# Preactivation convolution layer on 8 cores: the even sums of sample 1 on VectorE, with new engine orders

## The edit

The two halves of sample 1 join the list of those whose even sums VectorE adds. `gacc.1.0` and `gacc.1.1` leave TensorE's list, `gaccd.1.0` and `gaccd.1.1` join VectorE's. The lists of all engines and the tenants of the three PSUM units are made anew; the rest of the program is the same. The number of zero matmuls changes at some places of TensorE's list, as shown. The core of the diff:

```diff
-GE_ON_DVE = [(0, 0), (0, 1), (7, 0), (7, 1)]
+GE_ON_DVE = [(0, 0), (0, 1), (1, 0), (1, 1), (7, 0), (7, 1)]
...
 UNITS (a: first units of the list; the rest likewise handed out anew)
-        w.0.0 w.1.1 w.2.1 s.0.0 o.0.0 w.4.1 s.1.1 w.5.1 w.6.0 w.6.1 w.7.0 s.3.1 s.4.1 s.5.1 s.6.1 s.7.1
+        w.0.1 w.3.0 s.0.1 s.1.0 o.1.0 s.2.1 s.3.0 s.4.0 s.5.0 o.5.0 s.6.1 s.7.1
...
 PE
-        fillh.18 mean.0 var.0 fillh.6 wide.0.0 bias.0 fillh.2 mean.1 wide.0.1 var.1 wide.1.0 bias.1 fillh.2
-        mean.2 wide.1.1 var.2 heads.0 rowmax.0 behindw.2.0.1 bias.2 wide.2.0 sums.0 wide.2.1 wide.3.0 wide.3.1
-        fills.4.3 mean.3 erow.0.0 var.3 heads.1 behindw.2.3.0 erow.0.1 rowmax.1 wide.4.0 sums.1 urow.0.0
-        fillv.6.4 bias.3 resp.0.0 urow.0.1 proj.0.0 erow.1.0 heads.2 resp.0.1 rowmax.2 proj.0.1 sums.2
-        wide.4.1 gacc.1.0 wide.5.0 heads.3 urow.1.0 erow.1.1 rowmax.3 fills.2.4 erow.2.0 resp.1.0 gacc.1.1
+        fillh.18 mean.0 fillh.2 var.0 fillh.2 wide.0.0 bias.0 fillh.2 mean.1 wide.0.1 var.1 wide.1.0 bias.1
+        fillh.4 mean.2 wide.1.1 var.2 heads.0 rowmax.0 behindw.2.0.1 bias.2 wide.2.0 sums.0 fills.2.3 wide.2.1
+        fills.2.3 wide.3.0 wide.3.1 mean.3 erow.0.0 var.3 heads.1 erow.0.1 rowmax.1 fillv.2.4 wide.4.0
+        fillv.2.4 sums.1 bias.3 urow.0.0 resp.0.0 urow.0.1 proj.0.0 erow.1.0 heads.2 resp.0.1 rowmax.2
+        proj.0.1 sums.2 wide.4.1 wide.5.0 urow.1.0 heads.3 erow.1.1 rowmax.3 erow.2.0 resp.1.0 proj.1.0 sums.3
...
 DVE
-        stats.0 stats.1 mr.0 stats.2 cum.0.0 stats.3 cum.0.1 mr.1 stats.4 ratio.0.0 ratio.0.1 cum.1.0 max.0
+        stats.0 mr.0 stats.1 stats.2 cum.0.0 stats.3 cum.0.1 mr.1 stats.4 ratio.0.0 ratio.0.1 cum.1.0 max.0
...
-        gaccd.0.1 ratio.2 lnu.1 final.0.0 ao.1.0 ae.1.0 max.2 hot.2 cum.4.0 maxh.2 ebias.2 scan.1.0 final.0.1
-        d.2 ratio.3 lnu.2 cum.4.1 max.3 hot.3 ao.1.1 maxh.3 ae.1.1 ebias.3 scan.1.1 ao.2.0 ae.2.0 scan.2.0
+        gaccd.0.1 ratio.2 lnu.1 final.0.0 ao.1.0 ae.1.0 max.2 hot.2 cum.4.0 maxh.2 ebias.2 scan.1.0 gaccd.1.0
+        final.0.1 d.2 ratio.3 lnu.2 cum.4.1 max.3 hot.3 ae.1.1 ao.1.1 maxh.3 scan.1.1 ebias.3 ae.2.0 ao.2.0
+        gaccd.1.1 scan.2.0 cum.5.0 final.1.0 d.3 ratio.4 ae.2.1 ao.2.1 lnu.3 scan.2.1 cum.5.1 max.4 final.1.1
```

More of the change, by code:

```diff
@@ L56 @@
     "a": """
-        w.0.0 w.1.1 w.2.1 s.0.0 o.0.0 w.4.1 s.1.1 w.5.1 w.6.0 w.6.1 w.7.0 s.3.1 s.4.1 s.5.1 s.6.1 s.7.1
+        w.0.1 w.3.0 s.0.1 s.1.0 o.1.0 s.2.1 s.3.0 s.4.0 s.5.0 o.5.0 s.6.1 s.7.1
     """,
     "b": """
-        w.0.1 w.3.0 s.0.1 s.1.0 o.1.0 s.2.1 s.3.0 s.4.0 s.5.0 s.6.0 o.6.0 o.6.1 o.7.1
+        w.0.0 w.1.0 w.2.0 w.3.1 w.4.0 w.4.1 s.1.1 w.5.1 w.6.0 w.6.1 w.7.0 s.3.1 s.4.1 s.5.1 o.5.1 s.7.0 o.7.0
     """,
     "c": """
-        w.1.0 w.2.0 w.3.1 w.4.0 o.0.1 w.5.0 s.2.0 o.1.1 o.2.0 o.2.1 w.7.1 o.3.0 o.3.1 o.4.0 o.4.1 o.5.0 o.5.1
-        s.7.0 o.7.0
+        w.1.1 w.2.1 s.0.0 o.0.0 o.0.1 w.5.0 s.2.0 o.1.1 o.2.0 o.2.1 w.7.1 o.3.0 o.3.1 o.4.0 o.4.1 s.6.0 o.6.0
+        o.6.1 o.7.1
     """,
@@ L75 @@
[L75 to L79, removed]
@@ L80 @@
-        erow.6.0 urow.5.1 rowmax.7 proj.5.0 gacc.6.0 sums.7 erow.6.1 urow.6.0 proj.5.1 gacc.6.1 erow.7.0
-        urow.6.1 proj.6.0 fills.2.4 erow.7.1 urow.7.0 fills.2.4 proj.6.1 urow.7.1 proj.7.0 projq.7.1.1
-        projq.7.1.0
+        fillh.18 mean.0 fillh.2 var.0 fillh.2 wide.0.0 bias.0 fillh.2 mean.1 wide.0.1 var.1 wide.1.0 bias.1
+        fillh.4 mean.2 wide.1.1 var.2 heads.0 rowmax.0 behindw.2.0.1 bias.2 wide.2.0 sums.0 fills.2.3 wide.2.1
+        fills.2.3 wide.3.0 wide.3.1 mean.3 erow.0.0 var.3 heads.1 erow.0.1 rowmax.1 fillv.2.4 wide.4.0
@@ new lines @@
+        fillv.2.4 sums.1 bias.3 urow.0.0 resp.0.0 urow.0.1 proj.0.0 erow.1.0 heads.2 resp.0.1 rowmax.2
+        proj.0.1 sums.2 wide.4.1 wide.5.0 urow.1.0 heads.3 erow.1.1 rowmax.3 erow.2.0 resp.1.0 proj.1.0 sums.3
+        gacc.2.0 urow.1.1 fills.2.4 erow.2.1 urow.2.0 wide.5.1 resp.1.1 heads.4 proj.1.1 gacc.2.1 wide.6.0
+        rowmax.4 resp.2.0 urow.2.1 proj.2.0 wide.6.1 erow.3.0 sums.4 resp.2.1 wide.7.0 proj.2.1 gacc.3.0
+        heads.5 erow.3.1 urow.3.0 wide.7.1 fills.2.4 rowmax.5 erow.4.0 gacc.3.1 resp.3.0 sums.5 urow.3.1
@@ L83 @@
+        proj.3.0 gacc.4.0 erow.4.1 heads.6 resp.3.1 urow.4.0 proj.3.1 erow.5.0 rowmax.6 gacc.4.1 resp.4.0
+        urow.4.1 proj.4.0 sums.6 erow.5.1 gacc.5.0 resp.4.1 urow.5.0 proj.4.1 gacc.5.1 heads.7 erow.6.0
+        urow.5.1 rowmax.7 proj.5.0 gacc.6.0 sums.7 erow.6.1 urow.6.0 proj.5.1 gacc.6.1 erow.7.0 urow.6.1
+        proj.6.0 fills.2.4 erow.7.1 urow.7.0 fills.2.4 proj.6.1 urow.7.1 proj.7.0 projq.7.1.1 projq.7.1.0
     """,
@@ L85 @@
         devsq.0 rstd.0 scalewa.0 biasw.0 sq.0.0 devsq.1 cw.0.0 sq.0.1 rstd.1 scalewa.1 lnc.0.0 expc.0.0
[L86 to L95, removed]
+        biasw.1 lnc.0.1 expc.0.1 devsq.2 sq.1.0 sq.1.1 cw.0.1 rstd.2 cw.1.0 biasw.2 exph.0 cw.1.1 cw.2.0 chs.0
+        sq.2.0 lnc.1 expc.1 cw.2.1 sq.2.1 lnd.0 devsq.3 cw.3.0 sq.3.0 rstd.3 sq.3.1 cw.3.1 lno.0.0 lne.0.0
+        exph.1 lnc.2 chs.1 expg.0.0 expc.2 lno.0.1 lne.0.1 lnd.1 biasw.3 sq.4.0 expg.0.1 cw.4.0 lnc.3 expc.3
+        exph.2 lno.1.0 chs.2 lne.1.0 lnd.2 sq.4.1 cw.4.1 cw.5.0 sq.5.0 expg.1.0 lnc.4 exph.3 expc.4 lno.1.1
+        lne.1.1 chs.3 lno.2.0 lne.2.0 expg.1.1 expg.2.0 lnd.3 lnc.5.0 sq.5.1 lno.2.1 cw.5.1 expc.5.0 lnc.5.1
+        lne.2.1 cw.6.0 sq.6.0 exph.4 expg.2.1 expc.5.1 cw.6.1 sq.6.1 chs.4 lnc.6.0 lno.3.0 lnd.4 cw.7.0 sq.7.0
+        lne.3.0 lnc.6.1 expc.6.0 expg.3.0 cw.7.1 sq.7.1 exph.5 lne.3.1 lno.3.1 expc.6.1 chs.5 expg.3.1 lnd.5
+        lno.4.0 lnc.7.0 expc.7.0 lne.4.0 expg.4.0 lnc.7.1 lno.4.1 lne.4.1 exph.6 expg.4.1 expc.7.1 chs.6
+        lno.5.0 lne.5.0 lnd.6 expg.5.0 res.5.0 lno.5.1 lne.5.1 expg.5.1 exph.7 res.5.1 lno.6.0 lne.6.0 chs.7
+        expg.6.0 lnd.7 res.6.0 lno.6.1 lne.6.1 expg.6.1 lno.7.0 lne.7.0 res.6.1 expg.7.0 lno.7.1 lne.7.1
         res.7.0 expq.7.1.1 expq.7.1.0 res.7.1
@@ L98 @@
     "DVE": """
-        stats.0 stats.1 mr.0 stats.2 cum.0.0 stats.3 cum.0.1 mr.1 stats.4 ratio.0.0 ratio.0.1 cum.1.0 max.0
+        stats.0 mr.0 stats.1 stats.2 cum.0.0 stats.3 cum.0.1 mr.1 stats.4 ratio.0.0 ratio.0.1 cum.1.0 max.0
         hot.0 cum.1.1 maxh.0 mr.2 ebias.0 stats.5 stats.6 d.0 cum.2.0 stats.7 ratio.1 lnu.0 cum.2.1 ae.0.0
-        ao.0.0 max.1 hot.1 scan.0.0 maxh.1 gaccd.0.0 ebias.1 cum.3.0 cum.3.1 mr.3 ae.0.1 ao.0.1 d.1 scan.0.1
-        gaccd.0.1 ratio.2 lnu.1 final.0.0 ao.1.0 ae.1.0 max.2 hot.2 cum.4.0 maxh.2 ebias.2 scan.1.0 final.0.1
@@ L103 @@
-        d.2 ratio.3 lnu.2 cum.4.1 max.3 hot.3 ao.1.1 maxh.3 ae.1.1 ebias.3 scan.1.1 ao.2.0 ae.2.0 scan.2.0
[L104 to L111, removed]
+        ao.0.0 max.1 mr.3 hot.1 scan.0.0 maxh.1 gaccd.0.0 ebias.1 cum.3.0 cum.3.1 ae.0.1 ao.0.1 d.1 scan.0.1
+        gaccd.0.1 ratio.2 lnu.1 final.0.0 ao.1.0 ae.1.0 max.2 hot.2 cum.4.0 maxh.2 ebias.2 scan.1.0 gaccd.1.0
@@ new lines @@
+        final.0.1 d.2 ratio.3 lnu.2 cum.4.1 max.3 hot.3 ae.1.1 ao.1.1 maxh.3 scan.1.1 ebias.3 ae.2.0 ao.2.0
+        gaccd.1.1 scan.2.0 cum.5.0 final.1.0 d.3 ratio.4 ae.2.1 ao.2.1 lnu.3 scan.2.1 cum.5.1 max.4 final.1.1
+        hot.4 maxh.4 ebias.4 ratio.5.0 cum.6.0 final.2.0 ae.3.0 ao.3.0 scan.3.0 d.4 cum.6.1 ratio.5.1 lnu.4
+        final.2.1 cum.7.0 max.5 hot.5 ae.3.1 ao.3.1 scan.3.1 maxh.5 ebias.5 ae.4.0 ao.4.0 scan.4.0 ratio.6.0
+        d.5 ratio.6.1 lnu.5 final.3.0 ae.4.1 ao.4.1 max.6 hot.6 cum.7.1 scan.4.1 final.3.1 maxh.6 ebias.6
@@ L112 @@
+        ao.5.0 ae.5.0 ratio.7.0 scan.5.0 final.4.0 ao.5.1 ae.5.1 d.6 scan.5.1 lnu.6 ratio.7.1 final.4.1 max.7
+        hot.7 ae.6.0 ao.6.0 maxh.7 ebias.7 scan.6.0 final.5.0 ae.6.1 ao.6.1 d.7 scan.6.1 lnu.7 final.5.1
+        ae.7.0 ao.7.0 scan.7.0 gaccd.7.0 final.6.0 ao.7.1 ae.7.1 scan.7.1 gaccd.7.1 y.7.0 final.6.1 yq.7.1.1
+        yq.7.1.0 final.7.0 finalq.7.1.1 finalq.7.1.0
     """,
     "POOL": """
-        even.0.0 rstd1.0 biaso.0 rstd1.1 even.0.1 const.0 scalewa.2 even.1.0 erest.0 elo.0 even.1.1 minus.0
@@ L115 @@
[L115 to L119, removed]
@@ L120 @@
-        y.4.1 urest.6 ulo.6 y.5.0 minus.7 erest.7 elo.7 y.5.1 y.6.0 urest.7 ulo.7 y.6.1
+        even.0.0 biaso.0 rstd1.0 rstd1.1 even.0.1 const.0 scalewa.2 scalewa.3 even.1.0 even.1.1 erest.0
+        biaso.1 rstd1.2 elo.0 minus.0 even.2.0 diag.0 diag.1 urest.0 ulo.0 even.2.1 scalewa.4 scalewa.5
+        even.3.0 minus.1 erest.1 elo.1 y.0.0 even.3.1 y.0.1 urest.1 ulo.1 even.4.0 erest.2 minus.2 elo.2
+        urest.2 even.4.1 biaso.2 ulo.2 y.1.0 diag.2 minus.3 erest.3 biaso.3 elo.3 even.5.0 y.1.1 scalewa.6
@@ L121 @@
+        urest.3 even.5.1 ulo.3 scalewa.7 y.2.0 erest.4 even.6.0 minus.4 elo.4 y.2.1 even.6.1 diag.3 even.7.0
+        rstd1.3 urest.4 y.3.0 minus.5 ulo.4 erest.5 elo.5 y.3.1 diag.4 urest.5 even.7.1 y.4.0 minus.6 ulo.5
+        erest.6 elo.6 y.4.1 urest.6 ulo.6 y.5.0 erest.7 elo.7 y.5.1 minus.7 y.6.0 urest.7 ulo.7 y.6.1
     """,
@@ L123 @@
         stacke.0.0 stacke.0.1 stacke.0.2 stacke.0.3 stacku.0.0 stacku.0.1 stacku.0.2 stacku.0.3 stacke.1.0
[L124 to L128, removed]
```

(5 more changed lines are left out.)

## What the kernel has to compute

```python
xn = _gn(x)
w = einsum('nctv,oc->notv', xn, Wa) + ba            # 128 -> 128 channels, 8 heads of 16
w_sq = w * w
w_normed = w_sq / maximum(cumsum(w_sq), 1e-12) + denom_bias
Pi = softmax(sum(w_normed, -1) * temp, axis=2)      # over the 1600 positions
dots = cumsum(w_sq * Pi) / (cumsum(Pi) + 1e-08)     # G is the running sum on top
y = -(w * Pi) * (1 / (1 + dots))
out = x + relu(einsum('nctv,oc->notv', y, Wp) + bp + xn)
```

## Where the time went without the edit

| what | before |
|---|---|
| time, median of 2 runs | 143.68 us (141.97 to 145.4) |
| the profiled execution: its own time, span of its slowest core | 142.93 us, 141.4 us |
| spans of the 8 cores | 138.4 to 141.4 us |
| TensorE busy | 122.1 us, 86% |
| VectorE busy | 113.2 us, 80% |
| ScalarE busy | 99.0 us, 70% |
| GpSimd busy | 68.2 us, 48% |
| chain that ended last | PE 50%, DVE 14%, issue 12%, DMA 9%, ACT 6% |

### One profiled run, no edit

The page is one execution under the profiler, slowest core; times in us unless marked ns, Lnnn a source line. Parts: engine busy times, 40 slices in busy tenths (PEclk is TensorE's granted clock), DMA queues, the critical chain, the costliest instruction groups (busy, mean ns, idle before and its releaser), DMA issues.

```text
span 141.4 us, 2975 instructions; the slowest of 8 cores (138.4 to 141.4 us)
## 1 busy us (share of the span) xinstructions
PE 122.1 (86%) x714; PEld 70.6 (50%) x714; DVE 113.2 (80%) x201; ACT 99.0 (70%) x162; POOL 68.2 (48%) x104
## 2 busy tenths in 40 slices
PE   5968759969996988999989999999999998783980
PEld 2333425746564544555555565646656564352520
DVE  0426998489999997997998679989998977969780
ACT  3002878644999999689979689989577675936930
POOL 1000054037416799529575955685686386652000
PEclk9999985555799999999999999999999999997799
DMA  3999999300001010124400432141207101536056
GB/s 82 217 306 324 323 320 340 155 2 22 22 0 34 12 32 17 33 48 153 153 10 4 183 96 62 62 174 25 60 21 270 45 16 33 173 125 256 0 232 232
DMA packets 10480, 16.53 MB, mean 117 GB/s; under 512 B 7520, under 2 KB 8416, under 8 KB 10464
## 3 DMA queue, kind: packets, MB, share of 16 engines
q1 hardware_dynamic: 10464, 16.35, 36.1%
HBM read 7.29 MB, written 6.55 MB: 98 GB/s over the span
## 4 chain that ended last, share of the span: by engine, by line
PE 50%; DVE 14%; issue 12%; DMA 9%; ACT 6%; SPq 3%; POOL 1%; DVEq 1%; ACTq 0%; POOLq 0%
PE unit_c L435 12%; PE unit_a L435 9%; PE unit_c L593 8%; DMA x<-in_x 8%; PE head_ps L533 4%; PE unit_b L578 3%; DVE bn L864 3%; PE head_ps L435 3%; PE unit_b L553 3%; DVE g L977 3%; PE spare_ps L435 2%; SPq L401 2%; DVE g L966 1%; PE unit_a L578 1%; PE unit_a L553 1%
## 5 line engine op out<-in xcount | busy, mean ns | idle before, releaser
L834 POOL TENSOR_TENSOR cum<-g,cum 128x400 f32<-128x400 f32 x16 | 18.7, 1168 | 27.3 <-DVE cum L891 27.3
L840 POOL TENSOR_TENSOR w<-w,r 128x800 f32<-128x800 f32 x14 | 27.8, 1988 | 6.3 <-ACT r L721 6.2
L864 DVE BATCH_NORM_STATS2 bn<-x 128x6 f32<-128x400 f32 x32 | 16.0, 561 | 7.9 <-DMA x<-in_x 7.9
L593 PE MATMUL unit_c<-w,wp_neg 128*128 128x400 f32 x44 | 17.1, 510 | 0.9 <-ACT unit_c L734 0.9
L906 DVE SCALAR_TENSOR_TENSOR l<-l,g 128x800 f32<-128x800 f32 (+1 forms) x12 | 15.9, 1323 | 0.5 <-ACT l L676 0.5
L435 PE MATMUL unit_a<-x,wa_scaled 128*128 128x400 f32 x32 | 15.0, 599 | 0.0
L672 ACT ACTIVATE l<-cum,ln_floor 128x800 f32<-128x800 f32 (+1 forms) x12 | 14.2, 1185 | 0.9 <-POOL cum L834 0.9
L676 ACT ACTIVATE l<-l 128x800 f32<-128x800 f32 (+1 forms) x12 | 13.1, 1090 | 0.3
L435 PE MATMUL unit_c<-x,wa_scaled 128*128 128x400 f32 x24 | 10.9, 581 | 2.6 <-ACT wa_scaled L646 1.5
L435 PE MATMUL unit_c<-x,diag 128*128 128x400 f32 x32 | 12.6, 517 | 0.3 <-DVE w L1010 0.2
L435 PE MATMUL head_ps<-zeros 128*128 128x512 bf16 x28 | 9.4, 495 | 1.6 <-DVE zeros L1015 1.6
(11 more groups left out here) (124 smaller groups left out, 262.8 us busy)
## 6 DMA issues: line engine op xcount, KB each, us to landing
x<-in_x SPq DMA_DIRECT2D x7, 800.0 KB, 14.6
out<-w SPq DMA_DIRECT2D x7, 800.0 KB, 3.6
stack_e<-parts_e SPq DMA_DIRECT2D x32, 38.2 KB, 1.9
stack_u<-parts_u SPq DMA_DIRECT2D x32, 38.2 KB, 1.9
late<-in_late_in SPq DMA_DIRECT2D x1, 520.0 KB, 15.4
x<-in_x SPq DMA_DIRECT2D x1, 400.0 KB, 3.8
x<-in_x SPq DMA_DIRECT2D x2, 200.0 KB, 4.8
out<-w SPq DMA_DIRECT2D x1, 400.0 KB, 2.9
```

The lines of the kernel that those rows point to most:

```text
L593: last = nc.tensor.matmul(bank("o", n, h, e), wp_neg[:, :], one_run(wt[n], h, e), start=False, stop=True, skip_group_check=True)
L834: pool.tensor_tensor(one_run(cum[n], h, 0), one_run(gt[n], h, 0), odd_before(cum[n], h), ALU.add).then_inc(even_pool, 1)
L840: pool.tensor_tensor(half(wt[n], h), half(wt[n], h), half(rt[n], h), ALU.mult).then_inc(y_pool, 1)
L864: last = dve.bn_stats(bn[:, n, q, :], xt[n][:, q * PAIRS:(q + 1) * PAIRS])
```

## Timing with the edit

Slower: a run takes 3.5% more time than it did.

| what | before | after |
|---|---|---|
| time, median | 142.56 us (10 runs, 140.76 to 145.4) | 146.55 us (11 runs, 146.31 to 149.35) |
| ratio, after to before | | 1.0349, 95% interval 1.0294 to 1.0403 |
| the profiled execution: time, span of its slowest core | 142.93 us, 141.4 us | 147.62 us, 146.1 us |
| spans of the 8 cores | 138.4 to 141.4 us | 140.6 to 146.1 us |
| TensorE, VectorE busy | 122.1, 113.2 us | 118.9, 115.6 us |

A forecast was written before the change was run, and what follows sets the result against it. TensorE was taken to bound the kernel where the change acts. The terms gave 143.68 - 0.8 + 0.3 = 143.2 us; since the low clock may also end sooner, the likeliest was 142.6 us, range 139.9 to 145.2 us.

The forecast's parts named there:

- TensorE bounds the stretch: From 60 to 70 and 80 to 100 us TensorE was taken as the bound, busy 9.76 of 10 and 19.70 of 20 us.
- its two matmuls, 1.34 us, carry through with 0.8 us: Two identity matmuls leave TensorE, 0.67 us each; the gain at 60 to 70 us should carry to about 115 us.
- VectorE has 1.37 us free in ten: Around the second of VectorE's two added additions, 1.16 us in all, most fits; half a microsecond kept for later slip.
- Two more zero matmuls at half clock: Ahead of the statistics of samples 2 and 3, at 0.50 of full speed: up to 0.9 us lost.
- all moves of zero matmuls together 0.3 us: Added and removed zero matmuls, with sample 0's first mean multiplied earlier: a net loss near 0.3 us, clock left open.
- The zero matmuls that left between 43 and 49 us: Four leave there and four ahead of the last statistics; two behind each wide matmul of sample 2 about cancel these.
- The strongest way to be slower: A pause ahead of the first wide matmul brings low clock 4 us forward: 2 us, plus 0.9 us, giving 146.6 us.

## Review

### Why the prediction was wrong

The prediction was 142.6 us with a range to 145.2 and 8 in 100 for slower by over 2%; measured were 146.55 us, 3.5% slower.

**The main cause.** Among the orders made anew, GpSimd's list got four steps near 44 us in another order: the even running sums of sample 3 (first half) now stand ahead of the first step on sample 1's exponentials, and not behind it. In these traces a VectorE instruction that reads two operands from SBUF and a GpSimd instruction do not run together: the later one waits for the earlier. In its new place GpSimd's sum starts together with VectorE's second running sum and gets in first, and GpSimd's product y of sample 0 then gets in ahead of VectorE's sum of exponentials. VectorE's instructions took 1.92 us instead of 1.05, on all cores, and 2.88 us instead of 0.65 on five of eight cores; TensorE stood for up to 3.4 us behind them and came back at half its clock, where one projection took 2.9 us instead of 1.5. With these four steps alone put into the kernel before, its two shortest executions took 147.3 and 148.6 us against 141.9; with them alone put back in the changed kernel, its time fell from 146.55 to 144.82 us and its first finished half came 3.9 us sooner on the median core. The Trainium skill, "SBUF — State Buffer", section "Who interferes with whom", says that a VectorE instruction with two SBUF inputs contends with a GpSimd instruction that reads SBUF, that the shared port pair is an exclusive lock, and that issue order decides who blocks. The trace agrees: 0.87 us lost against a GpSimd instruction of 1.03 us whose start the records put within 0.05 us of VectorE's, and 1.55 us against one of 1.88 us that started 0.11 us ahead.

How much of it is the collision and how much the clock can be read where the four steps alone were put into the kernel before. All its cores meet the collision, and from the end of the first running sum of sample 3 to the first finished half one core, at full clock throughout, needed 11.15 us, the seven that fell to half clock 12.1 to 12.6, and the kernel before 8.1: 3.0 us for the collision, 1.0 to 1.5 us for the clock behind it.

**A second, smaller cause.** The store of sample 2, 800 KB, was issued in the midst of four DMAs of 38 KB for which TensorE waits. Putting it behind them alone brought 0.9 us (145.61 us). With both mended, GpSimd's steps and the store, the kernel took 142.32 us, as fast as before within the noise. The two single effects, 1.7 and 0.9 us, do not add up to the 4.2 us of both, since the time is that of the slowest of eight cores. The median core of each traced execution shows more:

| kernel | first finished half ends at | from there to the core's end |
|---|---|---|
| before | 52.6 us | 86.5 us |
| changed | 56.6 us | 87.6 us |
| changed, GpSimd's four steps put back | 52.75 us | 87.3 us |
| changed, store moved | 55.8 us | 86.1 us |
| changed, GpSimd's four steps put back and store moved | 53.6 us | 85.8 us |
| before, even sums moved alone | 52.3 us | 86.4 us |

The store is worth 1.5 us on a core, with either order of GpSimd. GpSimd's steps are worth 3.9 us up to the first finished half with the store in the midst, and 2.2 us with it moved, where three and not five cores met the second collision. The two kernels with GpSimd's steps put back have the same lists up to there and differ by 0.9 us, so such a number is good to about 1 us. What is left of the new orders loses 0.1 to 1.0 us up to the first finished half, with six or seven of eight cores at half clock for a while between 39 and 56 us, and gains 0.6 us behind it when the store is moved; which of their moves does either was not isolated.

Point by point:

- *TensorE bounds the stretch, and its two matmuls, 1.34 us, carry through with 0.8 us.* Wrong. With the even sums moved and nothing else, the time was 142.82 against 142.73 us, ratio 0.9973 (0.9912 to 1.0034). TensorE was 9.76 us busy in ten there, and the first matmul did lie on the chain that ended last, but with it gone TensorE waited 1.03 us instead of 0.18 for a VectorE step, on all cores. A full engine was read as the bound without asking what its next step waits for.
- *VectorE has 1.37 us free in ten and takes 1.16 us with half a microsecond of slip.* Nothing measurable was lost by it, in the same run.
- *Two more zero matmuls at half clock cost up to 0.9 us, and all moves of zero matmuls together 0.3 us.* At 44 us the two kernels were level within the spread of their cores, and ahead of 40 us the median core had 6.8 us at half clock in both; no run isolates the two added ones. The zero matmuls that left between 43 and 49 us were set off against others that came in, with no price for the clock. With GpSimd's steps put back, the changed kernel shows half clock near 47 us on six of eight cores, where the kernel before shows none, and 0.7 to 3.0 us more on the way to the first finished half there. That the missing zero matmuls are the reason was not shown.
- *The strongest way to be slower: a pause ahead of the first wide matmul brings the low clock forward, 146.6 us.* The number fell on the measured one by luck, the mechanism did not: low clock near 11 us came on three of eight cores (on one before the change), and the time was lost behind 44 us.
- *The step that failed* was the account of the change itself, "it takes two matmuls and moves zero matmuls": the prediction priced TensorE's and VectorE's lists and put the new orders of GpSimd's list and of the DMA queue at nothing, without a reason. Both causes lie in these: the four GpSimd steps, 147.3 and 148.6 us against 141.9 when put alone into the kernel before, and the store, 1.5 us on a core. GpSimd was busy for only 48% of the span.

### What to carry to other kernels

When a list of steps of VectorE or GpSimd is reordered, look at which VectorE steps with two SBUF operands become ready at the same moment as a GpSimd step: an engine of 48% load can hold up one of 80%, and the wait hides in the duration of a VectorE instruction, so compare the time of one instruction in the two traces (0.34 against 1.89 us) before looking at idle time. Keep a large store behind the small DMAs that a step waits for. And a busy engine can give nothing back if its next step waits for another one: ask of each removed instruction what its successor waits for.

### What the runs showed of the hardware

- A wait at the shared way into SBUF is booked as duration on either side: VectorE's 50-element scan 1.89 us instead of 0.34, and GpSimd's one-column product 0.86 instead of 0.18 us when VectorE's scan was in front. VectorE's instructions with one operand in PSUM did not stretch: 0.55 us at 46.19 us while GpSimd worked on 128x102 elements (0.35 us), as in the kernel before, where they take 0.57.
- Which of the two starts first decides. On cores 2, 3 and 5 of the changed kernel GpSimd's y of sample 0 started 0.7 to 1.4 us behind the step before it, not right behind it as on the others, and VectorE's sum of sample 1's exponentials took 0.53 us and not 2.88; cores 3 and 5 spanned 140.6 and 141.1 us, core 2, which ran longer at half clock there, 143.9, the five blocked ones 144.4 to 146.1. Core 3, GpSimd and then VectorE:

```profile
47.51 1.88 POOL L839 TENSOR_TENSOR w<-w,r 128x800 f32<-128x800 f32 x1 [0.74 <-ACT r L720]
```

```profile
46.84 0.31 DVE L941 TENSOR_TENSOR_SCAN D<-parts_e,head_ps 128x50 f32<-128x50 f32 x1
```

- Small DMAs behind a large one on the same queue are issued and land late. With the 800 KB store behind the first of the four of 38 KB, their issues took 3.8 us in all and they landed up to 3.9 us after issue; with the store moved behind the four, 2.5 us and up to 3.1; in the kernel before, 3.0 and up to 2.6 (core 4, 96 to 109 us). The Trainium skill, "DMA: Bandwidth & Descriptors", section "Queues, rings and completion order", says that each DMA engine consumes the descriptors of a ring in order, which fits.
